# Two expert loops: the conversion of the down rows moved from POOL to ACT, one table for shares and token numbers, and the split of x in one piece

### Which function is being tuned?

```python
# hidden_states: 2048 tokens x 256, E = 64 experts, TOP_K = 6, F = 176
scores = jax.nn.softmax(x @ gate_w.T, axis=-1)
topk_w, topk_idx = jax.lax.top_k(scores, TOP_K)
topk_w = topk_w / (topk_w.sum(-1, keepdims=True) + 1e-20)
...
C = CAP_FACTOR * ((A + E - 1) // E)                 # 384 rows for each expert
buf = jnp.zeros((E, C, D)).at[se, pos_c].add(...)   # the tokens of each expert
g = jnp.einsum('ecd,efd->ecf', buf, w_gate)
u = jnp.einsum('ecd,efd->ecf', buf, w_up)
# then silu(g) * u through w_down, times the token's share, added to the token's row
```

### What was edited?

POOL keeps the indirect additions alone. ACT converts the down rows, after the conversions of hidden. ACT also writes the row numbers that POOL's additions use. Shares and token numbers go into one table over all 64 experts (sent), which DVE fills; the copy in between (now) is gone. The two halves of x are converted and subtracted as one piece of 128x2x384 across two PSUM banks. Token numbers carry no offset, and the slots are cleared a second time, with the sums of moe_b, by DMAs issued at the start of the attention stage.

```diff
@@ -58,7 +58,6 @@
 NO_ROW = 1.0e6
 SHARED = [(0, 128), (128, 128), (256, 96)]
 
-FIRST_ROW = {"moe_a": 8192, "moe_b": 0}
 
 NH, NOPE, ROPE, RANK, VD = 16, 64, 64, 64, 64
 SM_SCALE = (NOPE + ROPE) ** -0.5
...
@@ -279,17 +278,19 @@
             dve.memset(core.eps[:, 1:2], RMS_EPS)
 
 
-def clear_slots(core, sp):
+CLEARED = 16 * (E1 + 2)
+
+
+def clear_slots(core, sp, name):
 
 
     view = core.slots_x.rearrange("(e p j) d -> e p (j d)", p=P, j=CT)
     with sp.Fori(0, E1) as e:
         sp.dma_start(view[bass.ds(e, 1), :, :].rearrange("a p n -> (a p) n"),
                      core.zero[:, :, :].rearrange("p j d -> p (j d)")).then_inc(core.cleared, 16)
-    for sums in core.sums.values():
-        for s in sums:
-            sp.dma_start(s.rearrange("(p t) d -> p t d", p=P), core.zero[:, 0:1, 0:D].to_broadcast([P, TILES, D])
-                         ).then_inc(core.cleared, 16)
+    for s in core.sums[name]:
+        sp.dma_start(s.rearrange("(p t) d -> p t d", p=P), core.zero[:, 0:1, 0:D].to_broadcast([P, TILES, D])
+                     ).then_inc(core.cleared, 16)
 
 
 class SmallWeights:
...
@@ -1081,7 +1082,6 @@
             dve.memset(before_b[:, :], 0.0).then_inc(carried, 1)
             dve.wait_ge(weights_in, 64)
             dve.tensor_copy(earlier[:, :], earlier_f[:, :]).then_inc(consts, 1)
-            dve.tensor_scalar(token[:, :], token[:, :], float(FIRST_ROW[name]), None, ALU.add)
             dve.wait_ge(carried, 1)
             dve.sem_inc(consts, 1)
             shared.vector_start(dve)
...
@@ -1147,8 +1147,7 @@
         hidden_b_halves = two("hidden_b_halves", [FBM, CAP], F32R)
         hidden_a_lo = two("hidden_a_lo", [P, CAP], F32R)
         y = two("y", [P, CT, D])
-        sent = two("sent", [P, CT, 2])
-        now = two("now", [P, CT, 2])
+        sent = sb("sent", [P, E1, CT, 2])
         row = two("row", [P, CT], U32)
 
         zeroed = sem("zeroed")
...
@@ -1194,6 +1192,8 @@
             step(E1 - 1, 1, E1 // 2, 0)
 
         first = lambda e: isinstance(e, int) and e == 0
+        at = lambda e: bass.ds(e, 1)
+        turned_x = core.high[:, 1024:2048].rearrange("p (k c) -> p k c", k=DK)[:, :, 0:CAP]
 
         def y_free(eng, par, nth):
 
...
@@ -1296,8 +1296,7 @@
         def _(act):
             def split(e, par, nth):
                 act.wait_ge(turned, e + 1)
-                for k in range(DK):
-                    act.copy(xt_hi[par][:, k, :], B[6 + k][:, 0:CAP]).then_inc(xt_hi_done, 1)
+                act.copy(xt_hi[par][:, :, :], turned_x).then_inc(xt_hi_done, 1)
                 act.wait_ge(w_in[par], 16 * nth)
                 act.copy(w_hi[par][:, :, :], w[par][:, :, :]).then_inc(w_hi_done, 1)
 
...
@@ -1311,18 +1310,24 @@
                 act.wait_ge(hidden_done, 2 * e + 4)
                 act.copy(hidden_b_halves[par][0:FB, :], hidden_b[par][UB:FBM, :]).then_inc(hidden_hi_done, 1)
 
+            def split_rows(e, par, nth):
+                act.wait_ge(rows_in[par], 48 * nth)
+                act.copy(rows_hi[par][:, :, :], rows[par][:, :, :]).then_inc(rows_hi_done, 1)
+
             def output(e, par, nth):
                 y_free(act, par, nth)
-                act.wait_ge(now_done, e + 1)
+                act.wait_ge(kept, e + 1)
+                act.copy(row[par][:, :], sent[:, at(e), :, 0].rearrange("p a j -> p (a j)"))
                 act.wait_ge(down_mm, e + 1)
                 for j in range(2):
-                    last = act.mul(y[par][:, j, :], B[3][:, j * D:(j + 1) * D], now[par][:, j, 1:2])
+                    last = act.mul(y[par][:, j, :], B[3][:, j * D:(j + 1) * D], sent[:, at(e), j, 1])
                 last.then_inc(y_act, 1)
 
             def step(e, par, nth, last):
                 if last != 0:
                     split(e + 1, 1 - par, following(par, nth))
                 silu(e, par)
+                split_rows(e, par, nth)
                 if not first(e):
                     output(e - 1, 1 - par, previous(par, nth))
 
...
@@ -1334,11 +1339,6 @@
 
         @block.gpsimd
         def _(pool):
-            def split_rows(e, par, nth):
-                pool.wait_ge(rows_in[par], 48 * nth)
-                pool.sem_inc(begun, 1)
-                pool.tensor_copy(rows_hi[par][:, :, :], rows[par][:, :, :]).then_inc(rows_hi_done, 1)
-
             def add(e, par, nth):
 
 
...
@@ -1353,7 +1353,6 @@
                                             oob_is_err=False, compute_op=ALU.add).then_inc(added[par], 16)
 
             def step(e, par, nth, last):
-                split_rows(e, par, nth)
                 if not first(e):
                     add(e - 1, 1 - par, previous(par, nth))
 
...
@@ -1372,13 +1371,12 @@
         @block.vector
         def _(dve):
             def split(e, par):
-                for k in range(DK):
-                    dve.wait_ge(xt_hi_done, 2 * e + k + 1)
-                    last = dve.tensor_tensor(xt_lo[par][:, k, :], B[6 + k][:, 0:CAP],
-                                             xt_hi[par][:, k, :].bitcast(F32), ALU.subtract)
-                last.then_inc(xt_lo_done, 1)
-
-                dve.tensor_copy(sent[par][:, :, :], x[par][:, :, AT:AT + 2]).then_inc(kept, 1)
+                dve.wait_ge(xt_hi_done, e + 1)
+                dve.tensor_tensor(xt_lo[par][:, :, :], turned_x, xt_hi[par][:, :, :].bitcast(F32), ALU.subtract
+                                  ).then_inc(xt_lo_done, 1)
+
+                dve.tensor_copy(sent[:, at(e), :, :].rearrange("p a j i -> p (a j) i"), x[par][:, :, AT:AT + 2]
+                                ).then_inc(kept, 1)
                 dve.wait_ge(w_hi_done, e + 1)
                 dve.tensor_tensor(w_lo[par][:, :, :], w[par][:, :, :], w_hi[par][:, :, :].bitcast(F32),
                                   ALU.subtract).then_inc(w_lo_done, 1)
...
@@ -1404,13 +1402,8 @@
             def output(e, par, nth):
                 y_free(dve, par, nth)
                 dve.wait_ge(down_mm, e + 1)
-                dve.tensor_scalar(row[par][:, :], now[par][:, :, 0], float(FIRST_ROW[name]), None, ALU.subtract)
-                dve.tensor_scalar(y[par][:, 2, :], B[4][:, 0:D], now[par][:, 2, 1:2], None, ALU.mult
+                dve.tensor_scalar(y[par][:, 2, :], B[4][:, 0:D], sent[:, at(e), 2, 1], None, ALU.mult
                                   ).then_inc(y_dve, 1)
-
-            def keep(e, par):
-
-                dve.tensor_copy(now[par][:, :, :], sent[par][:, :, :]).then_inc(now_done, 1)
 
             def step(e, par, nth, last):
                 if last != 0:
...
@@ -1419,16 +1412,10 @@
                 split_rows(e, par)
                 if not first(e):
                     output(e - 1, 1 - par, previous(par, nth))
-                if last != 0:
-                    dve.wait_ge(y_act, e + 1)
-                    dve.wait_ge(y_dve, e + 1)
-                    keep(e + 1, 1 - par)
 
             dve.sem_inc(y_dve, 1)
             dve.sem_inc(hidden_done, 2)
             split(0, 0)
-            dve.wait_ge(kept, 1)
-            keep(0, 0)
             over_steps(dve, step)
             output(E1 - 1, 1, E1 // 2)
 
...
@@ -1888,6 +1875,7 @@
         def _(sp):
             sp.dma_start(cos[:, :], io["cos_q"]).then_inc(loaded, 16)
             sp.dma_start(sin[:, :], io["sin_q"]).then_inc(loaded, 16)
+            clear_slots(core, sp, "moe_b")
 
         @block.tensor
         def _(pe):
```

More of the change, by code:

```diff
@@ L140, in __init__ @@
         self.slots_x = nc.dram_tensor("slots_x", [SLOTS, ROW], F32).ap()
-        self.sums = {n: [nc.dram_tensor(f"{n}_sum{i}", [TOKENS, D], F32).ap() for i in range(2)] for n in FIRST_ROW}
+        self.sums = {n: [nc.dram_tensor(f"{n}_sum{i}", [TOKENS, D], F32).ap() for i in range(2)] for n in ("moe_a", "moe_b")}
         self.cleared = ctx.enter_context(nc.semaphore("cleared"))
@@ L377, in _ @@
                     sp.wait_ge(weights_in, 16 * i + 16)
-                clear_slots(core, sp)
+                clear_slots(core, sp, "moe_a")
         @block.tensor
@@ L884, in _, with big_moe_stage, big_moe_route @@
             dve.wait_ge(added, GROUPS)
-def big_moe_stage(core, name, absorbed=None, final=False):
-    big_moe_route(core, name)
+def big_moe_stage(core, name, cleared, absorbed=None, final=False):
+    big_moe_route(core, name, cleared)
     big_moe_experts(core, name)
     big_moe_combine(core, name, absorbed, final)
-def big_moe_route(core, name):
+def big_moe_route(core, name, cleared):
     nc, io, X, B = core.nc, core.io, core.X, core.bank
@@ L1101, in _ @@
         def _(pool):
-            pool.wait_ge(core.cleared, 16 * (E1 + 4))
+            pool.wait_ge(core.cleared, cleared)
             for g in range(GROUPS):
@@ L1175, in big_moe_experts @@
         kept = sem("kept")
-        now_done = sem("now_done")
         added = [sem(f"added{i}") for i in range(2)]
@@ L2195, in moe_mla_stage @@
         absorbed = Absorbed(core, ctx)
-        big_moe_stage(core, "moe_a", absorbed)
+        big_moe_stage(core, "moe_a", CLEARED, absorbed)
         mla_stage(core, absorbed)
```

(2 more changed lines are left out.)

### What does the profiler show before the change?

How to read it: one execution, slowest core, us unless ns; L and a number is a source line. 1 busy time by engine, 2 the same in 40 slices (tenths; PEclk the granted TensorE clock), 3 DMA queues, 4 the chain that set the end, 5 groups by cost and what they waited for, 6 DMA issues and landing times. The chain is left out here.

```text
span 3092.6 us, 53263 instructions
## 1 busy us (share of the span) xinstructions
PE 2447.3 (79%) x17192; PEld 2089.3 (68%) x17192; DVE 1922.6 (62%) x4066; ACT 1510.3 (49%) x2889; POOL 1368.8 (44%) x1316
## 2 busy tenths in 40 slices
PE   6976679656788887259999999999997748877873
PEld 5853468435777776248888888888886427777773
DVE  5544455544666665357886786885875526666664
ACT  4322233434555554137775775775773425555552
POOL 0000000374666666035553453553540756666664
PEclk9985589777999998579999999999998869999997
DMA  8562100125656564400000000000000236656664
GB/s 325 179 111 44 30 1 1 68 103 150 149 147 155 146 151 106 115 14 1 0 1 1 0 1 1 0 0 1 0 0 17 95 117 154 155 144 152 153 148 126
DMA packets 187826, 252.33 MB, mean 82 GB/s; under 512 B 50432, under 2 KB 136256, under 8 KB 187584
## 3 DMA queue, kind: packets, MB, share of 16 engines
q1 hardware_dynamic: 123200, 199.80, 21.7%
q0 software_dynamic: 64512, 50.96, 8.9%
HBM read 157.42 MB, written 118.23 MB: 89 GB/s over the span
## 5 line engine op out<-in xcount | busy, mean ns | idle before, releaser
L2131 DVE TENSOR_REDUCE att_bias<-low 128x1 f32<-128x1024 f32 x256 | 312.1, 1219 | 182.4 <-PE low L1917 182.4
L2058 ACT CAST att_turned_hi<-high 128x512 fp32r<-128x512 f32 x512 | 275.3, 589 | 255.9 <-PE high L1927 248.6
L1350 POOL DMA_INDIRECT moe_a_sum<-moe_a_e_y,moe_a_e_row x192 | 300.5, 1565 | 179.7 <-issue 160.0
L1350 POOL DMA_INDIRECT moe_b_sum<-moe_b_e_y,moe_b_e_row x192 | 299.8, 1561 | 179.5 <-issue 160.1
L2172 DVE TENSOR_TENSOR att_turned_lo<-high,att_turned_hi 128x512 fp32r<-128x512 f32 x512 | 327.1, 680 | 1.7 <-ACT att_turned_hi L2058 1.7
L2101 POOL TENSOR_TENSOR att_raw<-att_raw,att_cos 128x512 f32<-128x512 f32 x64 | 82.0, 1281 | 484.6 <-ACT att_raw L2033 484.6
L2037 ACT ACTIVATE att_probs<-low,att_bias 128x1024 f32<-128x1024 f32 x256 | 288.8, 1128 | 15.6 <-DVE att_bias L2131 15.6
L1927 PE MATMUL high<-ident,att_probs 128*128 128x128 f32 x2048 | 267.5, 274 | 0.1
L1927 PEld LDWEIGHTS high<-ident,att_probs 128*128 128x128 f32 x2048 | 237.0, 141 | 38.4 <-issue 4.1
L1938 PE MATMUL high<-att_turned_hi,mla_latent 128*128 128x512 f32 x512 | 217.5, 425 | 1.1 <-DVE att_turned_lo L2172 1.1
L1917 PE MATMUL low<-mla_keys_hi,att_query_hi 128*128 128x512 f32 x512 | 207.5, 405 | 9.3 <-POOL att_query_lo L2105 5.3
(11 more groups left out here) (446 smaller groups left out, 7354.4 us busy)
## 6 DMA issues: line engine op xcount, KB each, us to landing
slots_x<-zero SPq DMA_DIRECT2D x64, 390.0 KB, 4.7
moe_a_e_x<-slots_x SPq DMA_DIRECT2D x64, 390.0 KB
moe_b_e_x<-slots_x SPq DMA_DIRECT2D x64, 390.0 KB
moe_a_e_w<-in_l_gate_up SPq DMA_DIRECT2D x64, 368.0 KB, 4.1
moe_b_e_w<-in_l_gate_up SPq DMA_DIRECT2D x64, 368.0 KB, 4.1
moe_a_e_rows<-in_l_down SPq DMA_DIRECT2D x64, 128.0 KB, 2.0
moe_b_e_rows<-in_l_down SPq DMA_DIRECT2D x64, 128.0 KB, 2.0
moe_a_e_rows<-in_l_down SPq DMA_DIRECT2D x128, 48.0 KB, 1.8
```

Of the source, the lines that this page charges most:

```text
L1350: pool.indirect_dma_start(out=core.sums[name][par], out_offset=bass.IndirectOffsetOnAxis(ap=row[par][:, j:j + 1], axis=0), in_=y[par][:, j ...
L2058: act.copy(turned_hi[par][:, 4 * q:4 * q + 4, j * P:(j + 1) * P], B[4 + q][:, :].rearrange("p (c k) -> p c k", k=P)).then_inc(hi_done[q], 1)
L2131: dve.tensor_reduce(bias[:, j % 2:j % 2 + 1], core.scores[j % 2][:, :], AX, ALU.max, negate=True).then_inc(bias_done, 1)
```

### How fast was the old version?

| | |
|---|---|
| time, median of 2 runs | 3096.37 us (3095.93 to 3096.81) |
| profiled execution | 3094.53 us, span 3092.6 us |
| busy share of the span | PE 79%, DVE 62%, ACT 49%, POOL 44% |
| mean granted TensorE clock | 0.888 |
| first and last down-row conversion, moe_a | 722.1 and 1228.1 us, 64 of them |
| first and last down-row conversion, moe_b | 2545.1 and 3050.5 us, 64 of them |

### Did it help?

Change in run time: -8.5%.

The changed kernel takes 2833.61 us (median of 2 runs, 2832.66 to 2834.57) against 3096.37 us: a ratio of 0.9151, interval 0.9112 to 0.9191, 262.8 us less. The profiled execution has a span of 2830.9 us against 3092.6.

The account below looks back on a forecast made before the run. The prediction took PE to bound the loops at 6.1 us an expert: (8.03 - 6.1) x 63 x 2 = 243 us; 3096 - 243 = 2853, stated as 2855 us, 8 times in 10 between 2815 and 2930.

Parts of the forecast that it names:

- The ring: Expert loops: POOL's conversion, DVE's subtraction and y, and POOL's additions wait in turn; 7.91 us from conversion to conversion.
- The step that missed: Expert loops after the change: PE bounds at 6.1 us an expert, POOL close at 5.58.
- ACT's wait for the next gate matmuls: Expert loops: ACT's added work, an estimated 0.8 us an expert, comes late in its step but fits inside this wait.
- The 8.03 us an expert: Time per expert in the two loops before the change, from which the gain was reckoned.
- The wait taken off PE: Expert loops: PE waited 77.6 us over 50 experts, 1.55 us each; cutting the ring removes this.
- PE's term: Expert loops: 8.03 - 1.55 = 6.5 us an expert, an estimated 6.1 if the gaps that lower the clock go.
- A ring of ACT, DVE and POOL: Expert loops: ACT's later y makes a new ring of 8.0 us, time stays 3090 us; within 2% had chance 0.04.
- the slow end of the range: Expert loops: 6.7 us an expert (2930 us) if ACT, DVE and POOL hold one another up or additions slow.
- The second clearing: Clearing the slots again in the attention stage, whose queues are nearly idle, costs nothing.

### Why was the prediction right, and where a step of it missed?

**The main cause.** The conversion of the down rows left POOL. In the kernel before it sat in a ring, a loop of waits across engines: POOL's conversion, DVE's subtraction of the rows, behind it in DVE's program the last third of y, then POOL's three additions, then POOL's next conversion. Measured from DVE's first hidden product of one expert to that of the next, an expert took 7.88 us before and 5.81 after. With the conversion on ACT and nothing else changed the kernel took 2858.72 us, 237 of the 262.8 us gained. With the conversion put back on POOL and all the rest of the change kept it took 3087.21 us, 0.28% less than before.

**The ring was half of it.** The prediction gave the wait in the ring as the reason. With DVE's two steps exchanged, y ahead of the subtraction, and POOL's work as it was, the time fell to 2959.36 us: 1.07 of the 2.07 us an expert came from order alone. POOL then ran without a gap over 0.31 us, and its own work, additions and conversion, took 6.81 us an expert. With the conversion on ACT alone an expert took 0.82 us less than that: POOL's work is shorter by the conversion. What is left, 0.18 us, belongs to the table, the merged split and the copies left out together; which of them was not tried.

**The step that missed: what bounds the loop afterwards.** The prediction took PE as the bound at 6.1 us an expert, and laid the work added to ACT into ACT's wait for the next gate matmuls, where it would cost nothing. ACT had hardly any such wait to fill. Before, between 2600 and 3000 us, nearly all of its waiting was for DVE's hidden product:

```profile
ACT moe_b_e_hidden_a_hi L1310 <- DVE moe_b_e_hidden_a L1388: 175.4, 51, 5.4
ACT moe_b_e_silu_b L1308 <- PE low L1261: 7.8, 14, 0.6
ACT moe_b_e_silu_a L1306 <- PE low L1261: 1.4, 8, 0.2
```

(What waited, for what: us in total, times, longest.) After, between 2500 and 2700 us, ACT and DVE wait for each other once in each of the 34 steps:

```profile
ACT moe_b_e_hidden_a_hi L1309 <- DVE moe_b_e_hidden_a L1386: 26.2, 34, 0.8
DVE moe_b_e_xt_lo L1375 <- ACT moe_b_e_xt_hi L1299: 20.1, 34, 1.2
```

This is a new ring: from the hidden product on DVE through ACT (two conversions of hidden, the down rows, the row numbers, y, x) to DVE's low parts of x and of the weights and the next hidden product. The conversion of the down rows (0.62 us) and the row numbers (0.19 us), which the change gave to ACT, lie on it. It takes 5.76 us in one step read from the timeline (from 2605.00 to 2610.76), and 5.76 us is the median of all steps in moe_b. With six of PE's 18 gate and up matmuls left out an expert still took 5.81 us, and the median step was 5.76. With one of three additions left out as well an expert took 5.73 us, and the median step was again 5.76. So neither PE, busy 0.982 x 5.81 = 5.70 us an expert after the change, nor POOL, whose additions need 5.55 us, sets that length. A run that shortens the new ring itself was not made; that it is the bound rests on these two runs and on the order of the waits. The sums of busy time per engine, 86% for DVE and 82% for ACT, could not show it, since each of the two spends part of the step waiting for the other. By these figures PE and POOL need nearly as long, so a shorter ring alone could give little.

**The terms.** The 8.03 us an expert that the prediction started from was read from the first and last conversion, but the first conversion runs ahead of its step while the loop fills; by the hidden product it is 7.88. The wait taken off PE did go, from 1.55 to 0.11 us an expert. PE's term was too high: 6.1 us against 5.70, with its granted clock at 0.98 where 0.95 stood before. So the loops gave (7.88 - 5.81) x 63 x 2 = 261 us where 243 were forecast. That the time came within 22 us of the forecast is in part luck: the ring that sets the length was not in the sum, and happens to lie close to what PE needs.

**The rivals.** A ring of ACT, DVE and POOL was named as the way to no gain, at the old length of 8.0 us, and the slow end of the range, 6.7 us, allowed for ACT, DVE and POOL holding one another up or for slower additions. ACT and DVE do hold one another up, but at 5.76 us. The additions did not slow: 1.55 us on POOL in the median before and after, and from issue to landing 8.0 us in the median before, 6.8 after. The second clearing was put at nothing; the stretch between the loops took 1325.0 us with it and 1326.2 without.

**The operation itself was no slower on POOL.** Converting 128 x 512 took at least 613 ns on POOL in moe_a of the kernel before and 621 ns on ACT after; its usual 1.19 us on POOL begins while the addition ahead of it still runs (in one step the conversion starts at 3001.25 us and the addition ends at 3001.81). The Trainium skill's GPSIMD Engine Reference, in the section on engine selection, says that elementwise work with one input goes at roughly line rate there; the least duration agrees. The price was the place in the order, and the time on an engine that the additions fill.

### What carries over to other kernels?

Where engines wait in a ring and none is busy all of the time (in the loop before, PE 80% and POOL 67%), write the ring out across engines: an operation that is ahead of its need in one engine's program can still be the link that another engine's in-order program makes late. Before moving work, try the order of the consumer: here, exchanging two steps of DVE gave half of the gain, with no work moved. Ask of an engine that gets new work which wait the work is to fill, and read that wait in the profile. After such a cut look for the next ring by following one step across engines, not by adding up busy time.

### What was not expected of the hardware?

An addition occupies POOL for 1.55 us, but its rows land much later. Over the transfers that touch the sums of moe_b, 192 of 202 of them additions, the time from issue to landing is 4.3 us at the least and 6.8 in the median after, 10.6 in the run with the conversion on ACT alone. The buffers of y come free only then: ACT and DVE together waited 20.1 us for them in moe_b after, and 48.5 us in that run. The Trainium skill's DMA: Bandwidth & Descriptors, in the section on the anatomy of one DMA issued by gpsimd, puts a transfer at 2.0 us plus its bytes at 436 GB/s; for 128 KB that is an estimate of 2.3 us. The additions took longer here, and the measurement decides. POOL's plain indirect writes of rows into the slots, in a stage where the DMA engines were busy 28% of the time and not 81%, landed after 2.4 us in the median; how much of the difference is the adding and how much the traffic was not tried.
